# A two-layer graph kernel: straight-line projection from x kept on chip, scores one chunk ahead, 49 node tiles, half a bias on GpSimd

**Profile.** One profiled execution on the slowest core, in us unless ns is written; L12 is line 12 of the kernel. 1 busy time (PEld: TensorE's weight loads), 2 busy tenths in 40 slices (PEclk: granted clock), 3 DMA queues, 4 the chain that ended last, 5 costly groups with the idle time before them and its releaser, 6 DMA issues. The chain is left out here.

```text
span 2489.6 us, 50355 instructions
## 1 busy us (share of the span) xinstructions
PE 2266.0 (91%) x12176; PEld 1848.9 (74%) x12176; DVE 2169.1 (87%) x6262; ACT 1917.0 (77%) x4056; POOL 1772.2 (71%) x1883
## 2 busy tenths in 40 slices
PE   5578969999999999999999999999999999999987
PEld 3434448878888888887878888888878887888865
DVE  5556749999999999999999999999999999999967
ACT  1345548888888888888888888888888888888855
POOL 3477337777777777777777777777777777777768
PEclk8779989999999999999999999999999999999989
DMA  8468658989999998998989999999989999998962
GB/s 277 139 148 240 210 187 279 278 271 276 283 278 273 278 281 275 281 282 274 283 273 279 276 280 279 282 279 283 278 276 275 281 277 275 284 284 280 278 221 102
DMA packets 317403, 649.63 MB, mean 261 GB/s; under 512 B 78015, under 2 KB 135956, under 8 KB 317372
## 3 DMA queue, kind: packets, MB, share of 16 engines
q0 software_dynamic: 132720, 431.09, 56.9%
q1 hardware_dynamic: 176524, 208.31, 27.6%
q10 hardware_dynamic: 8128, 9.90, 1.3%
HBM read 590.05 MB, written 59.03 MB: 261 GB/s over the span
## 5 line engine op out<-in xcount | busy, mean ns | idle before, releaser
L1016 POOL DMA_INDIRECT e_kv<-kv_tab,e_idx x1568 | 1529.3, 975 | 505.2 <-issue 453.9
L1205 DVE TENSOR_TENSOR e_gated<-e_kv,e_gate_ps 128x1024 f32<-128x1024 f32 x788 | 954.3, 1211 | 105.7 <-DMA e_kv<-kv_tab,e_idx 102.3
L1133 ACT ACTIVATE e_gate_ps<-e_gate_ps 128x1024 f32<-128x1024 f32 x786 | 793.8, 1010 | 258.1 <-PE e_gate_ps L1066 257.7
L1053 PE MATMUL e_sum_ps<-e_gated,weighed_hot 128*128 128x256 f32 x3168 | 815.1, 379 | 19.2 <-issue 17.0
L1065 PE MATMUL e_gate_ps<-wd_hi_lo,high 128*128 128x512 f32 x1572 | 724.0, 461 | 90.3 <-DVE e_gated L1205 87.8
L1053 PEld LDWEIGHTS e_sum_ps<-e_gated,weighed_hot 128*128 128x128 f32 x3168 | 571.9, 190 | 98.6 <-issue 17.8
L1066 PE MATMUL e_gate_ps<-wd_bias,low 128*128 128x512 f32 x1572 | 619.9, 394 | 0.0
L1215 DVE CUSTOM_DVE_ANT_0 e_gated<-e_gated,e_q_ps 128x256 f32<-128x256 f32 x1576 | 589.3, 407 | 0.5 <-PE e_q_ps L1085 0.5
L1149 ACT ACTIVATE weighed_hot<-hot,e_attn 128x128 f32<-128x128 bf16 x1580 | 515.8, 400 | 52.9 <-DVE e_attn L1225 50.9
L1065 PEld LDWEIGHTS e_gate_ps<-wd_hi_lo,high 128*128 128x128 f32 x1572 | 295.9, 188 | 176.9 <-DVE e_gated L1205 104.5
L1084 PE MATMUL e_q_ps<-q_win,hot_t 128*128 128x256 f32 x1572 | 396.5, 285 | 0.1
(11 more groups left out here) (154 smaller groups left out, 1586.8 us busy)
## 6 DMA issues: line engine op xcount, KB each, us to landing
e_attr<-attr_groups_dram SPq DMA_DIRECT2D x784, 128.0 KB
e_q_next<-q_tab SPq DMA_DIRECT2D x98, 256.0 KB
e_kv<-kv_tab,e_idx POOLq DMA_INDIRECT x1568
kv_tab<-l_kv_out SPq DMA_DIRECT2D x50, 256.0 KB, 3.5
q_tab<-l_q_out SPq DMA_DIRECT2D x50, 256.0 KB, 3.2
sum_tab<-e_sums SPq DMA_DIRECT2D x100, 128.0 KB
e_prior<-sum_tab SPq DMA_DIRECT2D x99, 128.0 KB
xt_tab<-xt_out SPq DMA_DIRECT2D x50, 132.0 KB, 2.9
```

Of the source, the lines that this page charges most:

```text
L1016: pool.indirect_dma_start(kv[:, k, :], None, kv_tab, bass.IndirectOffsetOnAxis(ap=idx[:, k:k + 1], axis=0)).then_inc(kv_landed[k // G][k % ...
L1053: last = nc.tensor.matmul(sum_ps[:, 0:H], weighed_hot[:, c % 2, k, :], gated[:, c * G + k, H:2 * H], start=(c == 0 and k == 0), stop=(c == ...
L1133: nc.scalar.activation(gate_ps[:, 2 * p:2 * p + 2, :], gate_ps[:, 2 * p:2 * p + 2, :], ACT.Silu).then_inc(silu_ready[s][p], 1)
L1205: nc.vector.tensor_tensor(gated[:, pair(s, p), :], kv[:, pair(s, p), :], gate_ps[:, 2 * p:2 * p + 2, :], ALU.mult).then_inc(gated_ready[s] ...
```

**Timings so far.**

| what | before |
|---|---|
| time, median of 3 runs (lowest to highest) | 2486.59 us (2483.33 to 2489.66) |
| profiled execution: its own time, its span | 2491.37 us, 2489.6 us |
| busy share of the span: PE, DVE, ACT, POOL | 91%, 87%, 77%, 71% |
| projection, first product copied to last | 37.00 to 94.92 us |
| layer 0, VectorE's first operation | 100.36 us |
| output stage, GpSimd's first operation | 2405.45 us |
| output stage, first transpose on PE | 2407.64 us |
| PE busy and granted clock, 2420 to 2430 us | 10.00 of 10 us, 1.00 |
| PE busy and granted clock, 2460 to 2470 us | 8.48 of 10 us, 1.00 |
| POOL busy, 2460 to 2470 us, 2470 to 2480 us | 10.00 and 9.38 of 10 us |

**Reference program.**

```python
# layer 0 (row, col = src, dst); only the first n edges' alpha is used
xt = (x @ weight).reshape(-1, heads, out_ch)
alpha = softmax(leaky_relu(alpha_l + alpha_r, 0.01), axis=1)   # from xt[row], xt[col]
tmp = einsum('nh,nhd->nd', alpha[:n], xt[col[:n]])
x = layernorm(x + broadcast(tmp over heads))
# layer 1
x_norm = layernorm(x) * ln_g + ln_b
q, k, v = x_norm @ Wq.T + bq, x_norm @ Wk.T + bk, x_norm @ Wv.T + bv
dk, dv = silu(edge_attr @ Wdk.T + bdk), silu(edge_attr @ Wdv.T + bdv)
attn = silu(sum(q[dst] * k[src] * dk, axis=1)) * cosine_cutoff(edge_weight)
agg = segment_sum(v[src] * dv * attn[:, None], dst)
x = layernorm(x + (x + agg @ Wo.T + bo))
```

**Patch.** The projection is written out for 49 tiles with three buffers in place of two; x is loaded once, in six pieces and a rest, into `x_sb`, and transposed from there. The loads of x and the stores to `xt_tab` are issued by SP. ScalarE copies the products in place of VectorE, and the small weights are loaded by GpSimd's queue in place of ScalarE's. The tables in HBM get one tile of zeros behind the 49 (not for `xt_tab` and `kv_tab`). In layer 0, the scores of chunk g+1 are taken within the mix of chunk g, and their exponential one chunk earlier. In the output stage GpSimd adds half the bias to x, once a tile, and VectorE doubles that sum as it adds the product. In the edge stage only one memset moves a few instructions ahead. The core of the diff:

```diff
-    TILES = -(-N // (P * LOT)) * LOT
-    NP = TILES * P
-    assert NP >= N + P, "a window that starts at the last node stays in the tables"
-    LOTS = TILES // LOT
+    TILES = -(-N // P)
+    NP = (TILES + 1) * P
...
+            SLOTS = 3
+            x_t = sb("x_t", [P, SLOTS, 2 * P], F32)
             xt_out = sb("xt_out", [P, LOT, TAB], F32)
+            pieces = [range(a, min(b, FULL)) for a, b in ((0, 2), (2, 6), (6, 12), (12, 24), (24, 36), (36, FULL)) if a < FULL]
+            piece_of = {t: i for i, part in enumerate(pieces) for t in part}
+            piece_of.update({t: len(pieces) for t in range(FULL, TILES)})
...
+                    def load(i):
+                        part = pieces[i]
+                        sp.dma_start(x_sb[:, part[0]:part[-1] + 1, :],
+                                     x[part[0] * P:(part[-1] + 1) * P, :].rearrange("(i p) c -> p i c", p=P)).then_inc(landed[i], 16)
+
+                    load(0)
                     sp.dma_start(w_ext[:, :, 0:H], weight.rearrange("(k p) n -> p k n", p=P)).then_inc(w_landed, 16)
                     sp.dma_start(attn[:, 0, :], attn_l.rearrange("h d -> (h d)").partition_broadcast(P)).then_inc(w_landed, 16)
                     sp.dma_start(attn[:, 1, :], attn_r.rearrange("h d -> (h d)").partition_broadcast(P)).then_inc(w_landed, 16)
-                    turn = Turns(sp, "sp_project", "now16 tiles")
-                    sp.sem_inc(out_free, LOT)
-
-                    def release(j):
-                        sp.wait_ge(stored[j], turn.now16)
-                        sp.sem_inc(out_free, 1)
-
-                    with sp.Fori(0, LOTS) as lot:
-
-                        for j in range(LOT):
-                            reached = turn.reach(j)
-                            sp.wait_ge(go, 1)
-
-                            sp.wait_ge(projected_copied, reached)
-                            sp.dma_start(xt_tab[bass.ds(lot * (LOT * P) + j * P, P), :], xt_out[:, j, :]).then_inc(stored[j], 16)
-                            if j >= 4:
-                                release(j - 4)
-                        for j in range(LOT - 4, LOT):
-                            release(j)
-                        turn.step()
+                    for i in range(1, len(pieces)):
+                        load(i)
+                    if REST:
+                        sp.wait_ge(pad_zero, 1)
+                        sp.dma_start(x_sb[0:REST, FULL, :], x[FULL * P:N, :]).then_inc(landed[len(pieces)], 16)
+                    for t in range(TILES):
+                        sp.wait_ge(projected_copied, t + 1)
+                        sp.dma_start(xt_tab[t * P:(t + 1) * P, :], xt_out[:, t % LOT, :]).then_inc(stored[t % LOT], 16)
+                    for j in range(LOT):
+                        sp.wait_ge(stored[j], 16 * len(range(j, TILES, LOT)))
...
-                    for j in range(LOT):
-                        pool.dma_start(x_in[:, j, :], x[j * P:(j + 1) * P, :]).then_inc(landed[j], 16)
...
+                    pool.wait_ge(small_landed, 16 * 4)
+                    nc.gpsimd.tensor_scalar(bo_half[:], bo_rep[:], half_one[:], no_shift[:], ALU.mult, ALU.add).then_inc(half_ready, 1)
+                    pool.wait_ge(half_ready, 1)
...
-                    act.dma_start(x_sb[:, 0:FULL, :], x[0:FULL * P, :].rearrange("(i p) c -> p i c", p=P)).then_inc(x_landed, 16)
-                    act.wait_ge(pad_zero, 1)
-                    act.dma_start(x_sb[0:REST, FULL, :], x[FULL * P:N, :]).then_inc(x_landed, 16)
...
-                    with act.Fori(0, LOTS):
-                        for j in range(LOT):
-                            act.wait_ge(turned, turn.tile(j))
-                            wait_slot(act, projected, j, turn)
-                            nc.scalar.copy(x_t[:, j % 2, :], turned_ps[:, j % 2, 0:H]).then_inc(turned_copied, 1)
-                        turn.step()
...
+                    def copy_turned(t):
+                        act.wait_ge(turned, t + 1)
+                        if t >= SLOTS:
+                            act.wait_ge(projected, t - SLOTS + 1)
+                        nc.scalar.copy(x_t[:, t % SLOTS, :], turned_ps[:, t % 2, 0:H]).then_inc(turned_copied, 1)
+
+                    def copy_projected(t):
+                        act.wait_ge(projected, t + 1)
+                        if t >= LOT:
+                            act.wait_ge(stored[t % LOT], 16 * (t // LOT))
+                        nc.scalar.copy(xt_out[:, t % LOT, :], xt_ps[:, t % SLOTS, 0:TAB]).then_inc(projected_copied, 1)
...
+                    for t in range(TILES + 2):
+                        if t < TILES:
+                            copy_turned(t)
+                        if t >= 2:
+                            copy_projected(t - 2)
+                        if t == TILES // 2:
+                            round_and_sine()
...
+                    turn_tile(0)
+                    turn_tile(1)
+                    pe.wait_ge(w_ready, 1)
+                    for t in range(TILES):
+                        if t + 2 < TILES:
+                            turn_tile(t + 2)
+                        pe.wait_ge(turned_copied, t + 1)
+                        if t >= SLOTS:
+                            pe.wait_ge(projected_copied, t - SLOTS + 1)
                         for k in range(2):
-                            last = nc.tensor.matmul(bias_ps[part][:, 0:b - a], b_wide[:, k, :], wqkv[:, k, a:b], start=(k == 0), stop=(k == 1))
-                        last.then_inc(bias_done, 1)
-                    pe.wait_ge(w_ready, 1)
-                    with pe.Fori(0, LOTS - 1):
-                        lot_products([True] * LOT)
-
-                    lot_products([((LOTS - 1) * LOT + j) * P < N for j in range(LOT)])
+                            last = nc.tensor.matmul(xt_ps[:, t % SLOTS, 0:TAB], x_t[:, t % SLOTS, k * P:(k + 1) * P], w_ext[:, k, :], start=(k == 0), stop=(k == 1))
+                        last.then_inc(projected, 1)
+                        if t == 8:
+                            bias_products()
...
-                    with dve.Fori(0, LOTS):
-                        for j in range(LOT):
-                            dve.wait_ge(projected, turn.tile(j))
-                            dve.wait_ge(out_free, turn.tile_before(j))
-                            nc.vector.tensor_copy(xt_out[:, j, :], xt_ps[:, j % 2, 0:TAB]).then_inc(projected_copied, 1)
-                        turn.step()
...
+                last = slice(TILES * P, (TILES + 1) * P)
+                for table, part in ((sum_tab, slice(0, H)), (q_tab, slice(0, H)), (q_tab, slice(H, 2 * H))):
+                    sp.dma_start(table[last, part], zeros[:]).then_inc(sums_zeroed, 16)
...
                     leaving = list(chunk(g - 1))
-                    for t in leaving[0:1]:
+                    if g == 0:
+                        probabilities(0)
+                    for t in leaving[0:2]:
                         evacuate(t)
-                    if g < CHUNKS:
-                        probabilities(g)
-                    for t in leaving[1:3]:
+                    if g + 1 < CHUNKS:
+                        probabilities(g + 1)
+                    for t in leaving[2:3]:
...
-                        if i in (2, 5):
-                            queries(meanwhile[i // 3:i // 3 + 1])
+                        if i in (2, 6):
+                            queries(meanwhile[i // 4:i // 4 + 1])
+                        if i == min(4, n) and g + 1 < CHUNKS:
+                            scores(g + 1)
+                            centre(g + 1)
...
-                    if g < CHUNKS:
-                        scores(g)
-                        centre(g)
+                    if g == 0:
+                        scores(0)
+                        centre(0)
...
-                for t in range(COUNT + 1):
-                    if t < COUNT:
-                        nc.gpsimd.tensor_scalar(x_sb[:, t, :], x_sb[:, t, :], 2.0, None, ALU.mult).then_inc(doubled, 1)
-                    if t >= 1:
-                        pool.wait_ge(doubled, t)
-                        nc.gpsimd.tensor_tensor(x_sb[:, t - 1, :], x_sb[:, t - 1, :], bo_rep[:], ALU.add).then_inc(rest_ready, 1)
+                for t in range(COUNT):
+                    nc.gpsimd.tensor_tensor(x_sb[:, t, :], x_sb[:, t, :], bo_half[:], ALU.add).then_inc(rest_ready, 1)
...
-                    nc.vector.tensor_tensor(x_sb[:, t, :], x_sb[:, t, :], out_ps[:, t % SLOTS, 0:H], ALU.add).then_inc(sum_ready, 1)
+                    nc.vector.scalar_tensor_tensor(out=x_sb[:, t, :], in0=x_sb[:, t, :], scalar=2.0, in1=out_ps[:, t % SLOTS, 0:H],
+                                                   op0=ALU.mult, op1=ALU.add).then_inc(sum_ready, 1)
```

More of the change, by code:

```diff
@@ L45 @@
 BLOCK = P * BLOCK_TILES
[L48 to L90, removed]
 def gnn_kernel(nc, x, src_tiles, dst_tiles, edge_weight_tiles, src_first, dst_first, attr_groups, n_edges,
@@ L123, in gnn_kernel @@
         bo_rep = keep("bo_rep", [P, H], F32)
```

(137 more changed lines are left out.)

24 lines of the change are left out of this document (4 added, 20 removed).

**After the run.** Run time went down by 1.7%.

The changed kernel takes 2445.5 us (median of 4 runs, 2444.25 to 2450.29) against 2486.14 us before (4 runs): 0.9828 of the time before, 95% interval 0.9806 to 0.9851, 41 us less.

| stage, from its first operation to the next stage's | before, us | after, us | difference |
|---|---|---|---|
| projection, to VectorE's first operation of layer 0 | 100.36 | 82.16 | -18.2 |
| layer 0, to GpSimd's first operation of the edge stage | 245.01 | 221.19 | -23.8 |
| edge stage, to GpSimd's first operation of the output stage | 2060.08 | 2051.75 | -8.3 |
| output stage, to the end of the span | 84.15 | 87.50 | +3.4 |
| span | 2489.6 | 2442.6 | -47.0 |

The account below looks back on a forecast made before the run. It took TensorE to bound projection and layer 0, and the output stage after the change (GpSimd before), with the edge stage unchanged. 11 + 5 + 11 = 27 us off 2486.6 gave 2460 us, range 2445 to 2474 us.

Parts of the forecast that it names:

- 11 + 5 + 11: The predicted savings in us: 11 in the projection, 5 in layer 0, 11 in the output stage, 27 in sum.
- about 380: The predicted share of the span, in us, of the three stages that change; the edge stage's some 2,080 us stays.
- Scores a chunk ahead fill waits that mostly cost TensorE nothing: Layer 0: TensorE runs back to back, a tile every 3.43 us; one tile less gives 3.4 us, 5 us in all.
- only the first chunks could gain: Layer 0: taking scores ahead helps only in the first chunks, where TensorE idles; part of the 5 us.
- the first product waits for the bias products, until 37 us: Projection: weights are there by 12.09 us; moving the bias products behind tile 8 starts the loop earlier, 11 us counted.
- some 14 us for stores queued behind x: Projection: stores behind 6.4 MB of x on SP's queue let it end at about 84 us, not near 70.
- Afterwards it spends 722 ns, and the bound becomes TensorE's tile of about 1.1 us: Output: GpSimd falls from 847 + 722 ns a tile, TensorE then bounds; 22 us less, about half, 11 us, counted.
- The feared other side: Layer 0: VectorE waits for gathers, starving TensorE about 4 us in ten chunks; about 2512 us; slower: chance 0.03.

**Why the prediction was right in its direction and wrong in its size.**

The forecast was 27 us less, 11 + 5 + 11 from projection, layer 0 and output. Measured were 41 us less: 2445.5 us, 0.9828 of the time before, where the range ended at 2445 us, 0.9833. All three terms were off: in the traces layer 0 gave 19 us and the projection 7 us more than forecast, the output stage 14 us less. The misses cancel in part, so it is luck that the sum came this near. (The three stages took 429.5 us before, not about 380; no term rests on that.)

**Main cause 1, layer 0: 24 us in the traces, forecast 5.** The step that failed, in the prediction's words: "Scores a chunk ahead fill waits that mostly cost TensorE nothing". It took TensorE's 3.43 us between two tiles within a chunk for the whole rhythm. The chunk of five tiles took 19.06 us, not 17.1: at each border TensorE's weight loads waited 2.54 us. The exponential of the next chunk's scores stood in ScalarE's program behind work on the chunk before, VectorE waited 4.82 us for it, and the next chunk's mix and norm came after that. With the scores a chunk ahead the hole is gone and TensorE is busy 20.00 of 20 us. With layer 0's old order put back alone, the kernel took 0.9894 of the time before in place of 0.9828, 16 us more, and a hole of 2.56 us stood at the chunk borders again. The forecast also said that only the first chunks could gain, and allowed under 2 us for it. That was right in part and far too small: the fourth to sixth chunk took 51.6 us in place of 68.5, with TensorE idle for up to 3.9 us of a chunk before and its granted clock at 0.84 to 0.86; with the old order put back they took 64.5 us. Dropping the 50th tile is worth another 3.4 us by the rhythm of a tile (not run alone).

**Main cause 2, the projection: 18 us earlier, forecast 11.** That the loop would start earlier at the same 1.11 us a tile was right. The step that failed is the reason: "the first product waits for the bias products, until 37 us". In the trace of before these products were done at 21.84 us. With them put back in front, the kernel took 0.9836 of the time before, no different from 0.9828. What held the start at 37 us were two engines. ScalarE issued the load of the whole x and was held for 19.44 us at the next DMA on that queue; VectorE had its own work until 35 us before it took a product. With the loads of x put back on ScalarE alone, the changed kernel took 13 us more (0.9882), and its first copy came at 31.78 in place of 20.45 us. In the kernel before, moving that load to SP alone gave nothing (0.9993), because VectorE then became the one waited for, for 10.85 us: the gain needed x off ScalarE's queue and, as that wait says, the copies off VectorE (these were not put back alone). The forecast had held back some 14 us for stores queued behind x; one copy waited 2.04 us.

**Output: 3.4 us longer in the traces, forecast 11 shorter.** The step that failed: "Afterwards it spends 722 ns, and the bound becomes TensorE's tile of about 1.1 us". It counted GpSimd's work as time of GpSimd alone. GpSimd did fall to 33.4 us in all, but its 49 adds, each of two tensors in SBUF and with nothing to wait for, held up VectorE's add on six variances for 19.42 us, until the last of them was done; meanwhile TensorE was nearly idle (0.66 of 10 us) and its granted clock fell to 0.50. With each add made to wait for the one before it, the kernel took 2423.85 us, 20 us less than the change as made, and the stage 69 us in place of 87.5: so the stage is 15 us shorter than before, the forecast gain and 4 us more. The gain was there, hidden by a new wait. The trace of before had a sign of it: VectorE's operation on six elements took 871 ns on the mean in the output stage, and a like one on five took 239 ns in layer 0.

```profile
L1437 DVE TENSOR_SCALAR o_padded_var<-o_mean_var 128x6 f32<-128x6 f32 (+3 forms) x10 | 8.7, 871 | 0.3
L784 DVE TENSOR_SCALAR l_padded_var<-l_mean_var 128x5 f32<-128x5 f32 (+2 forms) x11 | 2.6, 239 | 0.4
```

**The feared other side came only at the start.** It was that scores taken ahead wait for their gathered rows and hold back every chunk. They wait in the first chunks only (VectorE idle 2.17 and 6.96 us before them; the profile names the gather for the first of these), and after three chunks layer 0 was 4.8 us behind the kernel before. From the fourth chunk on there is no such wait.

**Open:** some 6 us of layer 0's gain; with the old order put back, 4 of them lay in the fourth to sixth chunk (64.5 us, against 68.5 and 66.4 in two executions of the old code). Open too are the 6.8 us of the projection that remain with the loads of x back on ScalarE, and the edge stage's 8 us between the two profiled executions, which is about its spread between executions.

**What to carry to other kernels.**

A rhythm has to be measured over a whole period, chunk borders included: a tile's spacing says nothing of the hole between chunks, and the busy share of a stretch (TensorE's 18.25 of 20 us in layer 0) shows it at once. When the first operation of a loop is late, list every engine that it needs and when each is free; with two late by the same time, freeing one gives nothing. A long stream of two-input operations on GpSimd with no waits can cost more than it saves: look for small VectorE operations that last too long.

**What the runs showed of the hardware that was not expected.**

An engine that puts some 6 MB of loads on its own queue was held itself: ScalarE for 19.44 us before, at the small DMA behind one load of 6 MB, and for 18.95 us over five loads of 0.5 to 1.5 MB when they were put there again; SP for 22.36 us at the small DMA when the one load was put there, and for 19.59 us over the five loads of the changed kernel. And 49 GpSimd adds of two SBUF tensors held off one VectorE instruction for 19.42 us, until their end, while 49 multiplications of one tensor, as unbroken, let it in within 0.63 us.
